# Deformable-convolution hats: the clip of the distances moved from VectorE to ScalarE, with the other sign

### What is the reference?

```python
off = conv3x3(x, w_off) + b_off                  # 27 channels: 9 taps x (dy, dx), 9 masks
o1, o2, m = split(off, 3)
mask = sigmoid(m)
py = hh - 1 + ky + dy                            # where each tap samples
px = ww - 1 + kx + dx
val = v00*(1-wy)*(1-wx) + v01*(1-wy)*wx + v10*wy*(1-wx) + v11*wy*wx
val = val * mask                                 # bilinear sample of 9 taps, masked
out = einsum('bckhw,ock->bohw', val, w) + b
x = x + relu(batch_norm(out))
```

### What does the change do?

ScalarE makes the hat itself, `Relu(1 - d)`, in place over each whole tile after that tile's last Abs and a drain; VectorE's two `min(d - 1, 0)` go. Both axes change sign, so the product of a wide and a tall hat is what it was. The clip of `hx` stands between the fourth and the fifth Abs, the clip of `hy` after the eighth and ahead of the attention's exponentials. VectorE's product with the masks now waits on ScalarE's clip of `hy` (a new semaphore), TensorE's wide spread on ScalarE's clip of `hx`.

```diff
+                def clip(to, ready):
+
+                    act.drain()
+                    act.activation(to[0:HR], to[0:HR], ACT.Relu, bias=1.0, scale=-1.0).then_inc(ready, 1)
...
                     if rows and k == 10:
-                        for r in range(6):
+                        for r in range(4):
+                            distances(r)
+                        clip(hx, hx_ready)
+                        for r in range(4, 6):
                             distances(r)
                     if rows and k == 11:
                         for r in range(6, 8):
                             distances(r)
+                        clip(hy, tall_ready)
                     if more and k == 11:
                         exponentials(j + 1)
                         own_heads(j + 1)
...
-                def wide_hats():
-
-                    dve.wait_ge(d_ready, (n + 1) * (2 * NB) + NB)
-                    dve.tensor_scalar(hx[0:HR], hx[0:HR], -1.0, 0.0, ALU.add, ALU.min).then_inc(hx_ready, 1)
-
                 def tall_hats():
 
-                    dve.wait_ge(d_ready, (n + 2) * (2 * NB))
-                    dve.tensor_scalar(hy[0:HR], hy[0:HR], -1.0, 0.0, ALU.add, ALU.min)
-                    dve.drain()
+                    dve.wait_ge(tall_ready, n + 2)
                     for b in range(NB):
                         dve.wait_ge(rows_mm, (n + 1) * (3 * NB) + (2 * NB + b + 1))
                         dve.tensor_tensor(hy[0:HR, b], hy[0:HR, b], ps[0:HR, bank["row", 2 * NB + b], :], ALU.mult)\
                            .then_inc(hy_ready, 1)
...
-                    if rows and k == 10:
-                        wide_hats()
```

More of the change, by code:

```diff
@@ L254, in program @@
         cof_mm, off_ev, pos_ready = sem("cof_mm"), sem("off_ev"), sem("pos_ready")
-        rows_mm, d_ready, hx_ready, hy_ready = (sem(n) for n in ("rows_mm", "d_ready", "hx_ready", "hy_ready"))
+        rows_mm, d_ready, hx_ready, tall_ready, hy_ready = (
+            sem(n) for n in ("rows_mm", "d_ready", "hx_ready", "tall_ready", "hy_ready"))
         tiles_ready, pat_mm, pat_ev = (sem(n) for n in ("tiles_ready", "pat_mm", "pat_ev"))
```

### What does the profiler show before the change?

The page is one execution under the profiler, slowest core; times in us unless marked ns, Lnnn a source line. Parts: engine busy times, 40 slices in busy tenths (PEclk is TensorE's granted clock), DMA queues, the critical chain, the costliest instruction groups (busy, mean ns, idle before and its releaser), DMA issues.

```text
span 6896.8 us, 154367 instructions
## 1 busy us (share of the span) xinstructions
PE 4757.5 (69%) x62060; PEld 2630.9 (38%) x62061; DVE 4303.6 (62%) x5672; ACT 2602.2 (38%) x4591; POOL 4382.8 (64%) x4258
## 2 busy tenths in 40 slices
PE   2344378878887888788877888788778878882100
PEld 1232234444444444444444444444444444441000
DVE  3545477777777777777777777777777763332221
ACT  1111134444444444444444444444444443331001
POOL 2777777777777777777777777777777730000530
PEclk8566579988988799979997999799989888876555
DMA  3122122212221222122212221222121110004127
GB/s 106 32 59 53 38 57 59 62 38 62 60 63 37 63 60 63 37 61 60 63 38 60 59 62 38 60 61 63 35 52 39 36 30 13 6 5 158 58 64 222
DMA packets 339323, 394.83 MB, mean 57 GB/s; under 512 B 78296, under 2 KB 213848, under 8 KB 337240
## 3 DMA queue, kind: packets, MB, share of 16 engines
q1 hardware_dynamic: 202968, 241.20, 11.7%
q0 software_dynamic: 135680, 143.93, 10.0%
HBM read 231.15 MB, written 152.11 MB: 56 GB/s over the span
## 4 chain that ended last, share of the span: by engine, by line
PE 42%; DVE 17%; POOL 13%; issue 10%; DVEq 6%; DMA 5%; ACT 5%; PEldq 1%; SPq 1%; ACTq 0%; PEld 0%; POOLq 0%
PE ps L1393 12%; POOL big L533 11%; PE ps L1404 6%; PE ps L1413 5%; PE ps L1427 4%; PE ps L1276 3%; PE ps L1307 3%; PE ps L1438 2%; DVEq L966 2%; PE ps L1379 2%; POOL big L554 2%; DVE big L994 2%; ACT big L665 2%; DVE big L965 2%; ACT big L684 2%
## 5 line engine op out<-in xcount | busy, mean ns | idle before, releaser
L533 POOL DMA_INDIRECT big<-kv_table,big x4096 | 4232.8, 1033 | 1352.6 <-issue 1241.5
L1393 PE MATMUL ps<-big,cst 32*64 32x256 f32 x18432 | 987.6, 435 | 315.5 <-ACT big L665 160.9
L994 DVE TENSOR_TENSOR big<-big,ps 128x512 f32<-128x512 f32 x1152 | 722.9, 683 | 732.4 <-PE ps L1393 729.8
L665 ACT ACTIVATE big<-ps 128x512 f32<-128x512 f32 x1152 | 604.1, 596 | 1114.7 <-PE ps L1393 1114.5
L1393 PEld LDWEIGHTS ps<-big,cst 32*64 32x64 f32 x18432 | 525.4, 148 | 900.8 <-issue 841.2
L1404 PE MATMUL ps<-big,wgt 128*128 128x512 f32 x1152 | 721.3, 717 | 0.0
L616 ACT ACTIVATE big<-big 128x1024 f32<-128x1024 f32 x256 | 270.5, 1057 | 892.8 <-DVE big L959 892.5
L1413 PE MATMUL ps<-big,wgt 128*128 128x512 f32 x1152 | 541.2, 617 | 30.2 <-DVE gm L835 22.3
L929 DVE TENSOR_TENSOR big<-big 128x1024 f32<-128x1024 f32 x256 | 314.4, 1228 | 337.9 <-DMA big<-kv_table,big 318.0
L1427 PE MATMUL ps<-big 64*32 64x144 f32 x16384 | 405.0, 330 | 135.3 <-DVE big L1003 63.6
L1317 PE MATMUL ps<-cst,big 128*128 128x128 f32 x2048 | 334.9, 318 | 214.5 <-ACT big L616 214.5
(11 more groups left out here) (151 smaller groups left out, 6646.4 us busy)
## 6 DMA issues: line engine op xcount, KB each, us to landing
kv_table<-big SPq DMA_DIRECT2D x64, 1024.0 KB, 6.8
big<-kv_table,big POOLq DMA_INDIRECT x4096
big<-x SPq DMA_DIRECT2D x128, 256.0 KB
xn_dram<-big SPq DMA_DIRECT2D x8, 2112.0 KB
y_dram<-big SPq DMA_DIRECT2D x65, 256.0 KB, 2.0
x_dram<-big SPq DMA_DIRECT2D x64, 256.0 KB
big<-y_dram SPq DMA_DIRECT2D x32, 512.0 KB, 4.3
big<-x_dram SPq DMA_DIRECT2D x32, 512.0 KB, 5.6
```

What stands on the lines that cost most here:

```text
L533: pool.indirect_dma_start(gat[:, n % GB, s, :], None, kv_entries[m % 2], bass.IndirectOffsetOnAxis(ap=idx[:, j * NS + s:j * NS + s + 1], a ...
L665: act.activation(wide[:, r], ps[:, bank["wide", e * KG + r], :], ACT.Copy).then_inc(wide_ev, 1)
L994: dve.tensor_tensor(samp.rearrange("p (b m k) s -> p m b k s", b=NB, m=KG)[:, r, b:b + 2, k], wide[:, r].rearrange("p (b s) -> p b s", b=2 ...
L1393: ins = pe.matmul(ps[a * 64:(a + 1) * 64, bank[name, e * KG + r], b * NQ * PP:(b + 1) * NQ * PP] .rearrange("p (q s) -> p q s", s=PP), c(n ...
```

### How fast was the old version?

| | |
|---|---|
| median of 3 runs | 6886.38 us (6875.9 to 6892.18) |
| profiled execution: its own time, its span | 6898.68 us, 6896.8 us |
| TensorE busy (matmul) | 4757.5 us, 69% |
| VectorE busy | 4303.6 us, 62% |
| ScalarE busy | 2602.2 us, 38% |
| GpSimd busy | 4382.8 us, 64% |
| chain that ended last | PE 42%, VectorE 17%, GpSimd 13%, issue 10%, ScalarE 5% |

### Faster or slower?

Run time went up by 0.62%.

The changed kernel took 6925.7 us, a median of five runs (6924.67 to 6940.89), against 6887.88 us (6875.9 to 6893.12) before: a ratio of 1.0062, 95% interval 1.005 to 1.0074, so 0.6% slower, some 38 us. The two profiled executions lie 27 us apart, 6923.9 us of span against 6896.8 us.

The account below looks back on a forecast made before the run. Around the hats a chain PE, ScalarE, VectorE, PE was taken to set the end; +35 us in quads with later products and -16 us where VectorE is late were summed to net +20 us, 6906 us, range 6865 to 6940.

Parts of the forecast that it names:

- the price of a clip: Each ScalarE clip of 96x2048 was estimated at 1.9 us, so 3.8 us of ScalarE for 2.4 us of VectorE.
- what the clips do beside attention: First clip's removal brings nearly nothing; products start 0.3 us later in some 32 quads, 0.7 in 16.
- The term for the eight phases without attention: In the 8 quads without attention nothing hides either clip, so each was put at 1.7 us of loss.
- 9.6 + 11.2 + 13.6 - 16: Losses of 32 quads at 0.3, 16 at 0.7, 8 without attention at 1.7, less 16 us where VectorE is late.
- In one quad of an image VectorE is late: There both clips come off VectorE's path, 2.4 us, for -16 us over seven such quads.
- The strongest way to the other side: Clips stretch GpSimd's gathers, delaying VectorE: 1.5 us off in 50 quads gives about 6810 us; no separate chance given.

### Why the direction was right and the size half, and which term was too small

The prediction was 6906 us, slower by 20 us, with a range of 6865 to 6940 us; the time was 6925.7 us, slower by 38 us (ratio 1.0062, 1.005 to 1.0074). The direction held, and so did the price of a clip and what the clips do beside attention within the stretch from a unit's eviction to its products. The term for the eight phases without attention was too small, and a part of the loss lies in no term at all; that the time fell into the range owes something to the range's width. (As put, the terms, 9.6 + 11.2 + 13.6 - 16, add to 18 us and not to 20.)

The main cause is the eight hat phases of the last image, which run without attention; a hat phase is the work on one unit's hats, eight Abs, two clips and four products with the masks. There the chain goes through ScalarE's eight Abs, the second clip and VectorE's products, with no attention beside it. The first clip, put between the fourth and the fifth Abs, adds its 1.91 us and 0.08 us of drain to that chain, where VectorE had clipped beside the Abs; the second adds 0.69 us, the difference of two engines' clips. From the eviction of a unit's result to the products it is 9.74 us in place of 7.06 us, and the eight units take 519.0 us in place of 496.9 us: 22.1 us more in one trace of each, beside 38 us between the medians. With VectorE's clips back in these eight phases alone the ratio fell from 1.0062 to 1.0026 and the stretch to 7.06 us; with ScalarE's clips in these phases alone it was 1.0033 and 9.74 us. With the first clip moved behind the eighth Abs, in these phases alone, the stretch was 7.75 us, the units took 498.1 us and the ratio was 1.0038.

Point by point:

- **A clip takes 1.9 us on ScalarE.** Right: 1.91 us.
- **Beside attention the first clip costs nothing, the second puts the products off by 0.3 us, by 0.65 to 0.7 us in slower quads.** Right for the stretch: 9.73 us became 9.99 us (0.26), and 10.86 us became 11.56 us (0.70) where TensorE's granted clock was lower (0.84 and 0.85 in two such stretches, 1.00 in two of the shorter ones). Over 48 such phases it was 16.8 us, where 20.8 us had been put. With the first tile alone on ScalarE the usual stretches were 9.71 and 10.86 us, so the whole rise is the second clip's, which holds up exponentials and products alike (TensorE's transposes waited 289.0 us for the exponentials, 214.5 us before).
- **In one quad of an image VectorE is late, and 2.4 us come off.** Right in size, wrong in the count: 13.46 us became 11.05 us, or 11.60 us at a lower clock, but in six quads and not seven, since VectorE is late where it also prepares a next image, and the last one with attention has none. Over the six it was 13.4 us, where 16 us had been put.
- **Eight phases without attention at 1.7 us, 14 us in all.** This is the step that failed, the mis-sized term, and no working was given for the 1.7 us: they cost 20.4 us in the stretches (from 57.54 to 77.95 us), 2.6 us each, and 22.1 us over the eight units. The chain there is longer by the first clip's whole length, 1.99 us with its drain, as it moves the fifth to eighth Abs, and by the second clip's 0.69 us on top.
- **What the sum left out beside attention.** With VectorE's clips back in the last image alone, 0.26% (0.16 to 0.36%) stayed, some 11 to 25 us, where the two terms above give 3.4 us in the traced pair (16.8 us more in 48 phases, 13.4 us less in six). A part lies where the first hats are made: from the seventh gathered window ahead of the first eviction of a convolution result (its product on VectorE begins at 842.60 us before, at 850.17 us after) to that eviction, two executions with VectorE's clips there took 147.2 and 150.2 us, and three with ScalarE's clips 153.0 to 154.6 us, about 5 us more. Why is not known. From that place to the eviction that opens the last image's units the same two executions took 4869.5 and 4855.7 us, and the three with ScalarE's clips 4869.0 to 4873.5 us: the executions of one kind differ by up to 14 us, so single traces do not place the rest, and its cause stays open. With the first tile alone on ScalarE in all phases a remainder of the same kind showed: 17 us more between the medians (1.0024), 4 us in the stretches.
- **The strongest way to the other side: GpSimd, freed of VectorE's clips, brings the time to 6810 us.** It fell, though its first half came true. GpSimd's gathers took 97 us less, and waited 98 us longer for a buffer (the waits for VectorE's release rose from 6.4 to 104.8 us, all idle time of its gathers from 1352.6 to 1437.8 us). VectorE's own waits for gathers stayed at 318 us, most of it (289.0 and 296.1 us) in the first 840 us, where no hats are made.

### What carries over to other kernels?

Whether it pays to move work to the less busy engine depends on the place where it lands in that engine's order. The same first clip did not lengthen the stretch to the products beside attention (9.73 and 9.71 us). Without attention it cost its whole 1.99 us where it stood in front of an Abs that the chain waited for, and nothing in the stretch once it stood behind the last one (7.75 us, and the 0.69 us over 7.06 are the second clip's). Take a kernel's phases one by one, the tail without the overlapped partner above all: eight of 64 phases made some 22 of 38 us of loss. A saving on an engine that runs ahead turned into waits for buffers here: GpSimd's gathers took 97 us less and waited 98 us longer.

### What did the runs show of the hardware?

VectorE's clips held up GpSimd's gathers. Timeline of the kernel before, around the two clips of a quad:

```profile
3425.33 1.67 POOL L533 DMA_INDIRECT big<-kv_table,big  x1 [0.30 <-issue]
3425.66 1.22 DVE L1019 TENSOR_SCALAR big<-big 96x2048 f32<-96x2048 f32 x1 [2.16 <-ACT big L684]
...
3428.56 0.94 POOL L533 DMA_INDIRECT big<-kv_table,big  x1 [0.30 <-issue]
...
3429.80 2.05 POOL L533 DMA_INDIRECT big<-kv_table,big  x1 [0.30 <-issue]
3430.52 1.22 DVE L1024 TENSOR_SCALAR big<-big 96x2048 f32<-96x2048 f32 x1
```

A gather takes 0.94 us alone. The two that a clip falls upon ended at 3427.00 and 3431.85, 0.12 and 0.11 us after the clips' ends at 3426.88 and 3431.74. Of the 114 gathers of that execution that a clip overlapped, 89 ended 0.10 to 0.13 us after the clip and 21 some 0.82 us after it. The Trainium skill tells of such a lock in SBUF — State Buffer (SBUF: two separate sides): while VectorE runs an operation in a mode that takes the port pair it shares with GpSimd, GpSimd cannot write its descriptors. In the same page's section A bandwidth-pool intuition that's wrong (but worth ruling out) the Trainium skill has a transfer beside a VectorE copy blocked until VectorE's end and some 115 ns; the trace of these clips agrees with that number in the 89.

Not the clips alone hold a gather. In the kernel after, 242 gathers began during the 128x1024 product L939, a TENSOR_TENSOR with both inputs in SBUF: their median was 1.51 us, and 204 of them ended 0.81 to 0.82 us after it. Of the 250 that began during L963, of the same shape with one input in PSUM, the median stayed at 0.94 us.

GpSimd's group and its waits for VectorE, before, after, and with the first tile alone on ScalarE:

```profile
L533 POOL DMA_INDIRECT big<-kv_table,big x4096 | 4232.8, 1033 | 1352.6 <-issue 1241.5 <-DMA kv_table<-big 104.7 <-DVEq L939 6.4
```

```profile
L534 POOL DMA_INDIRECT big<-kv_table,big x4096 | 4135.8, 1010 | 1437.8 <-issue 1228.2 <-DMA kv_table<-big 104.8 <-DVEq L949 104.8
```

```profile
POOL big L534 <- DVEq L948: 44.8, 53, 6.0
```

With both clips gone from VectorE the gathers took 97.0 us less and their waits for VectorE to free a buffer grew by 98.4 us; with one of the two gone these waits grew by 38.4 us.

Two profiled executions also differ where no hat has been made yet: the kernel after came to a certain gathered window ahead of the first hats at 850.17 us, that before at 842.60 us, and the run with ScalarE's clips in the last image alone at 852.70 us. Such 8 to 10 us between single executions are no effect of the change, so the argument rests on the medians and on the stretches.
